# A delta-rule attention layer on one core: scan evictions from VectorE to ScalarE, and a new order of FIR taps and hidden-layer products

### What is the reference?

```python
q = silu(causal_dwconv(x @ W_q, conv_w_q))      # k, v alike
beta = sigmoid(x @ W_b)
delta_out = delta_rule_chunkwise(q, k, v, beta) # per head: l2norm q, k; solve; then the scan:
def step(S, xs):
    q_i, k_i, u_i, w_i = xs
    local = where(strict, 0.0, q_i @ k_i.T)
    u_adj = u_i - w_i @ S
    o_i = q_i @ S + local @ u_adj
    return S + k_i.T @ u_adj, o_i
fir_s = causal_dwconv(v, fir_short_w)           # 3 taps
fir_l = causal_dwconv(v, fir_long_w)            # 31 taps
gate_in = concat([x, fir_s, fir_l, delta_out], -1)
hid = gelu(gate_in @ W_fuse1 + b_fuse1)
logits = hid @ W_fuse2 + b_fuse2                # softmax and sigmoid give p_ctx, p_val
o = p_ctx[0]*fir_s + p_ctx[1]*fir_l + p_ctx[2]*delta_out + p_val*v
out = rmsnorm(o) @ W_o
```

### What does the change do?

Of the scan, the masked state (`S`) and the scaled output (`d_tok`) are evicted by ScalarE, with two and four instructions, instead of one VectorE instruction each; `S` is zeroed once, and only its diagonal blocks are written. On VectorE, `scales` comes ahead of `o_sums(e, 1)`, `conv(b, 5)` comes after both `kq_sums`, fewer taps (19, were 25) lie in `join` and more in `main` (25, were 23, and 24, were 20), and the two row statistics move from the end of `join` into `main`, ahead of the scan's `u` additions. On TensorE, the sixth projection follows the transposes of k and q, two quarters of the hidden layer move ahead of the scan's first output, and the hidden layer's blocks 4 and 5 (long FIR), which lay between the last scan steps, come last, after blocks 6 and 7 (scan output). GpSimd's power for the row scales is split into k and q.

```diff
...
-FIR_EARLY = 20
+FIR_EARLY = 24
+FIR_JOIN = 19
...
-        w_tok = [sb(f"w_tok{j}", [P, D]) for j in range(2)]
...
-        S = [sb("S", [P, DB, P]), w_tok[1][:].rearrange("p (a c) -> p a c", a=DB)]
+        S = [sb(f"S{j}", [P, DB, P]) for j in range(2)]
...
+        w_tok = [hidT[:, 0, j * D:(j + 1) * D] for j in range(2)]
...
@@ -529,14 +531,6 @@
                 dve.wait_ge(ws_ps, d * 3 + t)
                 dve.wait_ge(u_in, d * 4 + 4)
                 nc.vector.tensor_tensor(uadj[:, t, :], bank(0, 0, D), uadj[:, t, :], ALU.add).then_inc(u_ready, 1)
-
-            def scan(d, t):
-                if t < NT - 1:
-                    dve.wait_ge(s_ps, d * 3 + t + 1)
-                    nc.vector.tensor_tensor(S[t % 2][:], bank(6, 0, D).rearrange("p (a c) -> p a c", a=DB), same_head, ALU.mult).then_inc(s_ready, 1)
-                dve.wait_ge(o_ps, d * 4 + t + 1)
-                nc.vector.tensor_tensor(by_head(d_tok[:, t, :]), by_head(bank(1, 0, D)),
-                                        spread(rs[d % 2][:, t, H:2 * H], 2, DK), ALU.mult).then_inc(d_ready, 1)
 
...
@@ -591,65 +585,55 @@
                     mix_sum(e, 3)
                 if b is not None:
                     kq_sums(b, 0)
+                    kq_sums(b, 1)
                     conv(b, 5)
-                    kq_sums(b, 1)
                 if e is not None:
                     o_norm(e, 0)
+                if b is not None:
+                    scales(b)
+                if e is not None:
                     o_sums(e, 1)
-                rest_of(3)
-                if b is not None:
-                    scales(b)
+                rest_of(4)
                 if e is not None:
                     o_norm(e, 1)
                 if b is not None:
                     masked_loc(b, 0)
-                rest_of(8)
+                rest_of(6)
                 if e is not None:
                     add_out(e, 0)
-                rest_of(10)
+                if b is not None:
+                    masked_loc(b, 1)
+                rest_of(FIR_JOIN - 14)
                 if e is not None:
                     add_out(e, 1)
-                    route_stats(e)
-                if b is not None:
-                    masked_loc(b, 1)
-                if b is not None and b + 1 < B:
-                    norm_stats(b + 1)
...
-                at = [FIR_EARLY + 25]
+                at = [FIR_EARLY + FIR_JOIN]
 
                 def last(n):
                     fir(d, at[0], min(at[0] + n, NFIR))
                     at[0] += n
 
-                if d is not None:
-                    scan(d, 0)
-                    last(5)
+                if e is not None:
+                    route_stats(e)
+                if nxt is not None:
+                    norm_stats(nxt)
+                if d is not None:
+                    last(2)
                     scan_u(d, 1)
                     last(5)
-                    scan(d, 1)
-                    last(5)
                     scan_u(d, 2)
-                    last(3)
-                    scan(d, 2)
                     last(5)
                     scan_u(d, 3)
+                    last(13)
                 if e is not None:
                     route_rows(e)
                 if nxt is not None:
                     norm_rows(nxt)
-                if d is not None:
-                    scan(d, 3)
                 if b == 0:
                     solve_first()
-                more(FIR_EARLY)
+                if b is not None:
+                    fir(b, 0, FIR_EARLY)
                 if e is not None:
                     route_scores(e)
 
...
-            def kq_pow(b, p):
+            def k_pow(b, p):
                 pool.wait_ge(ss_ready, b * 6 + 3 * p + 3)
-                pool.tensor_tensor(rs[b % 2][:, 2 * p:2 * p + 2, :], ss[:, 16 * p:16 * p + 16].rearrange("p (t h) -> p t h", t=2),
-                                   mhalf[:, 0:16].rearrange("p (t h) -> p t h", t=2), ALU.pow).then_inc(rs_ready, 1)
+                pool.tensor_tensor(rs[b % 2][:, 2 * p:2 * p + 2, 0:H], ss[:, 16 * p:16 * p + 16].rearrange("p (t h) -> p t h", t=2)[:, :, 0:H],
+                                   mhalf[:, 0:8].rearrange("p (t h) -> p t h", t=2), ALU.pow).then_inc(rs_ready, 1)
+
+            def q_pow(b):
+                pool.tensor_tensor(rs[b % 2][:, :, H:2 * H], ss[:].rearrange("p (t h) -> p t h", t=NT)[:, :, H:2 * H],
+                                   mhalf[:, 0:16].rearrange("p (t h) -> p t h", t=NT), ALU.pow).then_inc(rs_ready, 1)
...
-                    kq_pow(b, 0)
-                    kq_pow(b, 1)
+                    k_pow(b, 0)
+                    k_pow(b, 1)
+                    q_pow(b)
...
-            def uw_out(d, t):
+            def s_out(d, t):
+
+                act.wait_ge(s_ps, d * 3 + t + 1)
+                for a in range(2):
+                    q = slice(64 * a, 64 * a + 64)
+                    ins = nc.scalar.activation(S[t % 2][q, :, 64 * a:64 * a + 64], ps[q, 6, 0:D].rearrange("p (a c) -> p a c", a=DB)[:, :, 64 * a:64 * a + 64], ACT.Copy)
+                ins.then_inc(s_ready, 1)
+
+            def d_out(d, t, e):
+                act.wait_ge(o_ps, d * 4 + t + 1)
+                if t == 0:
+                    act.wait_ge(rs_ready, d * 3 + 3)
+                    if e is not None:
+                        act.wait_ge(mixb_ready, e * 8 + 8)
+                for h in range(H):
+                    at = h * DK
+                    ins = nc.scalar.activation(d_tok[:, t, at:at + DK], bank(1, at, at + DK), ACT.Copy, scale=rs[d % 2][:, t, H + h:H + h + 1])
+                ins.then_inc(d_ready, 1)
+
+            def dT_out(d, t):
+                act.wait_ge(dT_ps, d * 4 + t + 1)
+                nc.scalar.activation(dT[:, :, t * P:(t + 1) * P], bank(7, (t % 2) * D, (t % 2 + 1) * D).rearrange("p (a c) -> p a c", a=DB),
+                                     ACT.Copy).then_inc(dT_ready, 1)
...
@@ -882,7 +897,6 @@
                     silu(b, 0)
                     silu(b, 1)
                     tap3(b, 4)
-                    tap3(b, 5)
                     kq_out(b, 0)
...
                     kq_out(b, 2)
                     kq_out(b, 3)
+                    tap3(b, 5)
...
             def main(b, d, e, nxt):
                 if d is not None:
-                    for t in range(NT):
-                        act.wait_ge(dT_ps, d * 4 + t + 1)
-                        nc.scalar.activation(dT[:, :, t * P:(t + 1) * P], bank(7, (t % 2) * D, (t % 2 + 1) * D).rearrange("p (a c) -> p a c", a=DB),
-                                             ACT.Copy).then_inc(dT_ready, 1)
+                    s_out(d, 0)
+                    d_out(d, 0, e)
+                    dT_out(d, 0)
+                    s_out(d, 1)
+                    d_out(d, 1, e)
+                    dT_out(d, 1)
+                    s_out(d, 2)
+                    d_out(d, 2, e)
+                    dT_out(d, 2)
+                    d_out(d, 3, e)
+                    dT_out(d, 3)
                     if e is not None:
                         route_out(e)
                     for m in range(4):
@@ -1109,7 +1131,7 @@
                 gate_in = [xT[d % 2][:, 0, :], xT[d % 2][:, 1, :], firT[d % 2][:, 0, 0, :], firT[d % 2][:, 0, 1, :],
                            firT[d % 2][:, 1, 0, :], firT[d % 2][:, 1, 1, :], dT[:, 0, :], dT[:, 1, :]]
                 for c in range(lo, hi):
-                    ins = mm(bank(2 + m), w_f1[:, c, m * P:(m + 1) * P], gate_in[c], start=c == 0, stop=c == 7)
+                    ins = mm(bank(2 + m), w_f1[:, c, m * P:(m + 1) * P], gate_in[c], start=c == 0, stop=c == 5)
                 return ins
 
             def scan_ws(d, t):
@@ -1199,8 +1221,6 @@
                     t32(d, 1)
                 if b is not None:
                     project(b, 4, e)
-                    project(b, 5, e)
-                if b is not None:
                     pe.wait_ge(silu_done, b * 6 + 4)
                     kq_T(b, 0)
                     kq_T(b, 1)
@@ -1209,6 +1229,7 @@
                 if b is not None:
                     kq_T(b, 2)
                     kq_T(b, 3)
+                    project(b, 5, e)
                 if d is not None:
                     z64(d)
                 if b is not None:
@@ -1242,6 +1263,12 @@
                 if e is not None:
                     out_T(e, 2, b)
                     out_T(e, 3, b)
+                if d is not None:
+                    if d == 0:
+                        pe.wait_ge(gate_w_in, 16)
+                    if b is not None:
+                        pe.wait_ge(Y_ready, b * 4 + 4)
+                    hidden(d, 0, 0, 2)
                 if e is not None:
                     out_mm(e, 2)
                     out_mm(e, 3)
@@ -1251,54 +1278,50 @@
 
             def main(b, d, e, nxt):
                 if d is not None:
-                    if d == 0:
-                        pe.wait_ge(gate_w_in, 16)
+                    hidden(d, 1, 0, 2)
```

(122 more changed lines are left out.)

### Where does the old version spend its time?

The page is one execution under the profiler, slowest core; times in us unless marked ns, Lnnn a source line. Parts: engine busy times, 40 slices in busy tenths (PEclk is TensorE's granted clock), DMA queues, the critical chain, the costliest instruction groups (busy, mean ns, idle before and its releaser), DMA issues. The chain is left out here.

```text
span 1887.0 us, 22830 instructions
## 1 busy us (share of the span) xinstructions
PE 1651.2 (88%) x8588; PEld 1106.1 (59%) x8588; DVE 1015.0 (54%) x2271; ACT 543.3 (29%) x1180; POOL 731.7 (39%) x883
## 2 busy tenths in 40 slices
PE   4389988897989898987449999999999999999997
PEld 2265746565666656574327666677576655666664
DVE  3788898989898998884631101111113333434431
ACT  3261616162533526131211122111212222222221
POOL 1238585766666675831032333432332111011100
PEclk9689899999999899979669999999999999999999
DMA  3110110111111111100422233331331000000000
GB/s 110 28 30 15 26 43 15 51 24 29 45 29 46 28 34 23 41 13 23 145 89 41 63 81 84 89 80 27 84 56 12 1 23 23 23 23 23 12 12 11
DMA packets 108317, 77.98 MB, mean 41 GB/s; under 512 B 57384, under 2 KB 101424, under 8 KB 108208
## 3 DMA queue, kind: packets, MB, share of 16 engines
q1 hardware_dynamic: 95920, 59.74, 11.2%
q0 software_dynamic: 12288, 16.79, 5.3%
HBM read 51.34 MB, written 25.17 MB: 41 GB/s over the span
## 5 line engine op out<-in xcount | busy, mean ns | idle before, releaser
L383 DVE SCALAR_TENSOR_TENSOR a_firT<-a_v_ch,a_fir_lw,a_firT 128x511 f32<-128x511 f32 (+14 forms) x480 | 362.6, 820 | 0.0
L1546 DVE TENSOR_SCALAR ex_ye<-ps,gT 128x256 f32<-128x256 f32 x64 | 30.9, 483 | 389.8 <-PE ps L1911 389.8
L1911 PE MATMUL ps<-ex_w,ex_mid 128*128 128x256 f32 x1024 | 224.0, 379 | 0.0
L1898 PE MATMUL ps<-ex_gx,ex_w 128*128 128x512 f32 x512 | 222.3, 594 | 0.0
L1911 PEld LDWEIGHTS ps<-ex_w,ex_mid 128*128 128x128 f32 x1024 | 193.9, 190 | 29.8 <-issue 4.3
L1731 POOL DMA_INDIRECT acc_dram<-ex_ye,idxT x64 | 100.2, 1566 | 278.6 <-DVE ex_ye L1546 278.4
L1794 ACT ACTIVATE ex_mid<-ps 128x512 f32<-128x512 f32 x128 | 76.4, 597 | 381.6 <-PE ps L1898 381.6
L1898 PEld LDWEIGHTS ps<-ex_gx,ex_w 128*128 128x128 f32 x512 | 97.4, 191 | 118.5 <-issue 118.2
L718 POOL TENSOR_TENSOR a_prod<-a_Yp,a_spare 128x126 f32<-128x126 f32 (+22 forms) x217 | 119.5, 551 | 110.0 <-DMA a_Yp<-y_dram 94.4
L1112 PE MATMUL ps<-a_firT,a_w_f 128*128 128x512 f32 x256 | 125.6, 614 | 20.3 <-DVE a_firT L383 20.3
L720 POOL TENSOR_TENSOR a_spare<-a_spare,a_prod 128x126 f32<-128x126 f32 (+22 forms) x217 | 114.4, 527 | 17.0
(11 more groups left out here) (279 smaller groups left out, 2981.0 us busy)
## 6 DMA issues: line engine op xcount, KB each, us to landing
ex_w<-in_L_ffn_w SPq DMA_DIRECT2D x16, 1024.0 KB, 8.9
a_xa<-in_L_attn_hidden_states SPq DMA_DIRECT2D x8, 512.0 KB, 4.1
a_xr<-in_L_attn_hidden_states SPq DMA_DIRECT2D x8, 512.0 KB, 4.7
a_Yp<-y_dram SPq DMA_DIRECT2D x16, 256.0 KB, 3.8
acc_dram<-a_xr SPq DMA_DIRECT2D x8, 512.0 KB, 2.9
xn_dram<-a_gxn SPq DMA_DIRECT2D x8, 512.0 KB, 3.2
l_xw<-acc_dram SPq DMA_DIRECT2D x8, 512.0 KB, 3.9
out<-l_xw SPq DMA_DIRECT2D x8, 512.0 KB, 2.9
```

The costliest lines, as they stand in the source:

```text
L383: nc.vector.scalar_tensor_tensor(out[:, kind, c, s:], v, w[:, c, n - 1 - s:n - s], out[:, kind, c, s:], ALU.mult, ALU.add).then_inc(fir_st ...
L1898: ins = mm(ps[:, up_bank(e, half, f), :], w1[j][:, c, f * P:(f + 1) * P], gx[j][:, c, half * 512:(half + 1) * 512], start=c == 0, stop=c = ...
L1911: ins = mm(dn_slot(n), mid[half][:, f, (n % 4) * CAP:(n % 4 + 1) * CAP], w2[j][:, f, :], start=f == 0, stop=f == FB - 1)
```

### How fast was the old version?

| | before |
|---|---|
| median of 3 runs (us) | 1898.08 (1897.51 to 1898.68) |
| the profiled execution's own time (us) | 1888.8 |
| its span in the profile (us) | 1887.0 |
| TensorE busy | 1651.2 us, 88% |
| VectorE busy | 1015.0 us, 54% |
| ScalarE busy | 543.3 us, 29% |
| GpSimd busy | 731.7 us, 39% |

### What was predicted before the run?

In layer 0's attention VectorE and TensorE were taken as nearly full, waiting for each other, VectorE with hardly any slack. Gains of 1 + 3 + 3 + 1 = 8 us gave 1890 us, range 1878 to 1900.

### Faster or slower?

New time over old: 0.9955, so close to no change.

| | before | after |
|---|---|---|
| median (us) | 1896.33 (8 runs, 1889.98 to 1898.68) | 1886.81 (8 runs, 1879.08 to 1892.36) |
| ratio, 95% interval | | 0.9955 [0.9933, 0.9976] |
| profiled execution (us) | 1888.8 | 1883.7 |
| VectorE busy (us) | 1015.0 | 1002.1 |
| ScalarE busy (us) | 543.3 | 587.4 |

The kernel is faster by 9.5 us in the medians.

The account below looks back on a forecast made before the run.

Parts of the forecast that it names:

- TensorE's waits for the last taps, the scaled Gram matrix and the residual sum: Layer 0's attention: TensorE's three largest waits addressed, 43 us; not expected back whole, as VectorE has hardly any slack.
- A full step would gain 0.5 us: Full step of layer 0's attention: 3.8 us leave VectorE, 3.3 us return as gaps; about 0.5 us gained.
- 3.8 us of evictions and of waiting for the last scan output: VectorE, full step: seven scan evictions, about 2.5 us without overlaps, and the 1.27 us last scan output wait go.
- 3.3 us of new waits for the scan: VectorE, between scan additions: five taps take 4.0 us, TensorE needs about 5.8; two 1.4 us gaps, 0.5 at the first.
- There would be two full steps: Layer 0's attention pipeline: two full steps, each gaining about 0.5 us, give 1 us of the sum.
- The thin steps: Steps not full: 3 us gained in each of the first two, 1 us in the step without a new item.
- the wait for the squares of k and q: VectorE, first step: waits 6.57 us; a projection and its eviction moved behind them should help give 3 us.
- The feared way to a slower kernel: Four small ScalarE evictions lengthen every scan step: 2 us more in four steps, thin steps give nothing, 1904 us; slower 0.16.

### Why the forecast held, and where its sum was wrong

The main cause of the 9.5 us is the move of the scan's seven evictions for each item from VectorE to ScalarE. With them alone the kernel takes 1886.6 us (ratio to before 0.9963 [0.9949, 0.9977]); with everything else of the change and the evictions left on VectorE it takes 1893.3 us (0.9985 [0.9972, 0.9999]); with both, 1886.8 us (0.9955 [0.9933, 0.9976]). All the reordering together is worth 2 to 3 us (by its interval, anything from nothing to 5).

The traces show why the one counts and the other hardly does. The six full steps of the pipeline together, in us:

| kernel | time | VectorE busy | VectorE idle |
|---|---|---|---|
| before | 619.0 | 553.9 | 65.2 |
| evictions moved, old orders | 612.7 | 537.7 | 75.1 |
| new orders, evictions on VectorE | 618.8 | 558.8 | 60.0 |
| the change | 612.2 | 544.8 | 67.4 |

Moving the evictions takes 14 to 16 us of work from VectorE, and 7 to 10 us of it come back as waits. The new orders take 5 to 8 us of waits from VectorE, but its instructions take 5 to 7 us longer in them, so next to nothing is left. Of these 5 to 7 us the FIR taps have about 3 (the same 408 taps took 304.9 us before and 308.0 with the change); why they take longer isn't known.

VectorE's waits in the six full steps (in total, how many, the longest), before: for the scan output (`a_d_tok`) and the softmax's exponentials (`a_g_den`); after: for the product that each of the scan's additions (`a_uadj`) takes, and for the exponentials:

```profile
DVE a_d_tok L538 <- PE ps L1142: 12.8, 7, 4.8
DVE a_g_den L522 <- ACT a_g_ex L855: 11.1, 5, 2.2
```

```profile
DVE a_uadj L533 <- PE ps L1144: 27.1, 18, 3.2
DVE a_g_den L524 <- ACT a_g_ex L870: 1.9, 3, 1.5
```

The same from 100 us to the end of the second step, which has no item to mix yet, before and then after:

```profile
DVE a_d_tok L538 <- PE ps L1142: 3.1, 1, 3.1
```

```profile
DVE a_uadj L533 <- PE ps L1144: 7.4, 3, 3.8
```

The forecast was 1890 us, 8 us less than the 1898 us then measured, from four claims.

- **TensorE's waits for the last taps, the scaled Gram matrix and the residual sum would not come back as time, since VectorE has no slack.** Right. The first and the last are gone and the other nearly so, and yet the reorderings without the evictions leave the six full steps as long as before. TensorE's idle time moved to the router's rows instead, where it waits 24.3 us between 40 and 680 us. The other half, that VectorE alone paces a step, holds for the changed kernel and not for the old orders: there, with only the evictions gone, VectorE waited 4.3 us at the end of a full step for TensorE's scores and logits. A step that should have gained 3.6 us (2.3 of evictions, 1.3 of waiting for the last scan output) gained 0.2.
- **A full step would gain 0.5 us: 3.8 us of evictions and of waiting for the last scan output go, 3.3 us of new waits for the scan come.** The mechanism is there, with other sizes. The waits for the scan output that go are 2.1 us a step, forecast 1.3; the new waits for the scan's additions are 4.5 us, forecast 3.3. VectorE's busy time fell by 1.5 us a step and not by 2.5. The sum missed a wait that goes, the one for the softmax's exponentials: 11.1 us became 1.9, as TensorE and with it ScalarE reached the next step sooner. That belongs to the new orders: with the evictions alone this wait stayed at 2.2 us a step. In all a full step gained 1.1 us.
- **There would be two full steps.** Wrong: the batch has eight items, and six steps are full. This miscount and the mis-sized step together turned 1 us into the 6.8 us measured.
- **The thin steps would give 7 us: 3 us in each of the first two, 1 us in the last.** This is the step that failed. Up to the end of the second step the changed kernel loses 1.6 us (0.4 when the loading at the start, which differs from trace to trace, is left out), and the tail gains 1.0. In the first step the wait for the squares of k and q shrank by 0.6 us, though the end of its triangular solve did come 1.0 us sooner. In the second, four more taps are done ahead, and VectorE waits 7.4 us for the scan's additions, where it had waited 3.1 us for the last scan output. A wait in a thin step was taken for time that an earlier input gives back; the new order put another wait in its place.

The sum was near the measured time because two errors cancelled, not because its parts were right: that was luck. The feared way to a slower kernel, that ScalarE's four small evictions lengthen every scan step, didn't come. The scan's additions are 5.9 us apart in the changed kernel, and as far apart when VectorE makes the evictions in the same orders (5.7 and 5.9 us); before the change they were 9.3 and 7.4 us apart. The forecast's sum for it was also off: 2 us in each of four steps on 1898 us make 1906, not 1904.

What the new order costs is shown as well. With the same 25 late taps dealt out as 3, 7, 7, 8 around the scan's additions in place of 2, 5, 5, 13, the kernel takes 1863.6 us (0.9831 [0.9814, 0.9847] of before), 23 us less than the change as made. In the six full steps VectorE's waits for the additions, 27.1 us above, are then

```profile
DVE a_uadj L533 <- PE ps L1144: 5.5, 12, 2.6
```

and these steps take 591.8 us, 20.4 us less, with VectorE's busy time nearly as it was (543.8 us). So the change as made left most of those 23 us in waits of VectorE that its own filler could cover.

What stays open: the traces, one execution each, place 5 to 6 of the 9.5 us. With the evictions alone the last two full steps got 2.5 and 3.1 us shorter, the first got 1.4 us longer, and so did the two steps behind them, by 3.1 us; why the steps differ wasn't tried.

### What carries over to other kernels?

Where two engines are both at 90%, removing waits of one is worth what the other one's order allows: find the engine that ends a step, list its busy time and its waits for one step, and sum only those. When work leaves an engine that carries filler, deal the filler out again by the time between the results that it waits for; here 5 taps of about 4 us stood between results 5.9 us apart, and filling the gaps was worth more than twice the change itself. The order of one engine is tuned to that of its partner: here TensorE's half of a reordering, alone, cost 32 us. And count the steps of the pipeline in the trace before multiplying by them.

### What did the runs show of the hardware?

Ten identical taps cost 6.67 us in the first step, where GpSimd had no instruction, and 9.52 us in a full step, where GpSimd was busy with 8.32 us of work in the same stretch. Both rows are VectorE's, before the change:

```profile
93.26 6.67 DVE L383 SCALAR_TENSOR_TENSOR a_firT<-a_v_ch,a_fir_lw,a_firT 128x510 f32<-128x510 f32 x10
```

```profile
378.62 9.52 DVE L383 SCALAR_TENSOR_TENSOR a_firT<-a_v_ch,a_fir_lw,a_firT 128x510 f32<-128x510 f32 x10
```

A tap reads two tensors from SBUF. The Trainium skill, "SBUF — State Buffer", section "Who interferes with whom", states that a VectorE instruction with two SBUF inputs contends with a GpSimd instruction that reads SBUF. The two rows agree with it; no run here took GpSimd's work away to show it by itself. Over the whole kernel it didn't decide this change: the 480 such taps of the long filter took 362.6 us before and 363.0 us after.

TensorE's waits have an aftermath. After it had stood 3.78 us for the router's rows, eight products of the hidden layer took 5.29 us, where eight like them took 3.60 us right behind. TensorE after the change:

```profile
366.72 0.66 PE L1181 MATMUL ps<-const,a_gxn 128*128 128x128 f32 x4 [3.78 <-DVE a_gxn L510]
367.22 5.29 PE L1134 MATMUL ps<-a_dT,a_w_f 128*128 128x512 f32 x8
...
372.78 3.60 PE L1134 MATMUL ps<-a_firT,a_w_f 128*128 128x512 f32 x8
```

The windows of the changed kernel show the mean granted clock beside it (columns: length, TensorE busy and its instructions, granted clock, DMA share, GB/s): 0.68 of full speed in that stretch, between the two levels of 1.2 and 2.4 GHz, and full speed after it. DMA was busier in that stretch too (a share of 0.65), but eight other products of the same step took 5.39 us at a mean granted clock of 0.69 with a DMA share of 0.00, behind TensorE's waits of 0.39, 1.02 and 0.47 us.

```profile
367.20:372.50 5.30, 5.30 (x12) 0.68 0.65 200
372.70:385.00 12.30, 12.19 (x64) 1.00 0.34 54
```
